# Down projection of an expert in five products a tile: rows split 112 and 64, one scaling moved to ScalarE

## What was changed

The 176 rows are taken as 112 and 64. The 112 keep their three products. For the 64, the low part of the hidden rows is stored in partitions 64 to 127 under the high part, and the weights of these 64 rows are loaded twice, so that one product of 128 rows gives high times high and low times high; one more of 64 rows gives high times low. VectorE's subtraction for a hidden tile becomes two instructions. The scaling of the second tile's result goes from VectorE to ScalarE, behind the down weights' high copy and ahead of the next hidden tile's high copy. The weights of the down projection come by three transfers (128, 64 and 64 rows) instead of one of 176 rows. The branch for experts with over 256 rows is changed alike and left out here.

```diff
@@ -17,7 +17,8 @@
 PAIRS = 4
 KC = 2
 E, F, TOPK = 32, 176, 6
-FH = F // 2
+FA = 112
+FB = F - FA
 FS = 2 * F
 FS_CHUNKS = [(0, 128), (128, 128), (256, 96)]
 TOKENS = B * P
@@ -123,7 +124,7 @@
         wsd = sb("wsd", [P, 3, T])
 
         wgu, at = carve(arena[:, :], 0, RING, KC, 2 * F)
-        wd = carve(arena[:, :], at, RING, 2, T)[0][0:FH]
+        wd = carve(arena[:, :], at, RING, 2, T)[0]
         tok_a = sb("tok_a", [P, YR, TILES], U32)
 
 
@@ -136,7 +137,7 @@
         h, at = carve(probs_flat, at, TILES, F)
         hs, at = carve(probs_flat, at, 2, FS)
         sgs, at = carve(probs_flat, at, 2, FS)
-        slotT, hT = sgs[:, 0, 0:T], hs[0:FH, 0, 0:2 * P]
+        slotT, hT = sgs[:, 0, 0:T], hs[:, 0, 0:2 * P]
         slot, _ = carve(xs_flat, 0, RING, TILES, ROW)
 
 
@@ -144,10 +145,8 @@
         wgu_r, at = carve(parts_a[:, :], at, 2, 2, KC, 2 * F)
         wd_at = at
         wd_r, _ = carve(parts_a[:, :], at, 2, 2, 2, T)
-        wd_r = wd_r[0:FH]
         slotT_lo, at = carve(parts_b[:, :], 0, 2, TILES * KC * P)
         hT_r, _ = carve(parts_b[:, :], at, TILES, 2, 2 * P)
-        hT_r = hT_r[0:FH]
 
         wsgu_r, wsd_r = sb("wsgu_r", [P, 2, 2, KC, FS], F32R), sb("wsd_r", [P, 2, 3, T], F32R)
         hsT_r, _ = carve(parts_a[:, :], wd_at, 2, 2, 3 * P)
@@ -224,7 +223,10 @@
         def load_weights(eng, e, r, done):
             eng.dma_start(wgu[:, r, :, 0:F], of_expert(w_gate, e, "e (c p) f -> e p c f", p=P)).then_inc(done, 16)
             eng.dma_start(wgu[:, r, :, F:2 * F], of_expert(w_up, e, "e (c p) f -> e p c f", p=P)).then_inc(done, 16)
-            eng.dma_start(wd[:, r, :, :], of_expert(w_down, e, "e (c p) n -> e p c n", p=FH)).then_inc(done, 16)
+            down_rows = w_down[e] if isinstance(e, int) else w_down[bass.ds(e, 1)].rearrange("a f n -> (a f) n")
+            eng.dma_start(wd[:, r, 0, :], down_rows[0:P, :]).then_inc(done, 16)
+            for half in range(2):
+                eng.dma_start(wd[half * FB:(half + 1) * FB, r, 1, :], down_rows[FA:F, :]).then_inc(done, 16)
 
         def load_slots(eng, e, r, n, t0, done):
             rows = slot_dram.rearrange("(e c) w -> e c w", c=SLOTS)[:, 0:CAP, :]
@@ -516,9 +518,8 @@
                 pe.wait_ge(s_h[t], e + 1)
                 if e >= 1:
                     pe.wait_ge(s_hTl[t], e)
-                for c in range(2):
-                    last = pe.transpose(bank[4 + t][0:FH, c * P:(c + 1) * P], h[:, t, c * FH:(c + 1) * FH], ident)
-                last.then_inc(s_hps[t], 1)
+                pe.transpose(bank[4 + t][:, 0:P], h[:, t, 0:P], ident)
+                pe.transpose(bank[4 + t][0:FB, P:2 * P], h[:, t, FA:F], ident).then_inc(s_hps[t], 1)
 
             def down(e, r, t):
                 if t == 0:
@@ -527,11 +528,11 @@
                 pe.wait_ge(s_hTl[t], e + 1)
                 if e >= 1:
                     pe.wait_ge(s_ys[t], e)
-                for c in range(2):
-                    last = three_passes(bank[6 + t][:, 0:T],
-                                        (hT_r[:, t, 0, c * P:(c + 1) * P], wd_r[:, r % 2, 0, c, :],
-                                         hT_r[:, t, 1, c * P:(c + 1) * P], wd_r[:, r % 2, 1, c, :]), c == 0, c == 1)
-                last.then_inc(s_y[t], 1)
+                y_ps = bank[6 + t][:, 0:T]
+                three_passes(y_ps, (hT_r[0:FA, t, 0, 0:P], wd_r[0:FA, r % 2, 0, 0, :],
+                                    hT_r[0:FA, t, 1, 0:P], wd_r[0:FA, r % 2, 1, 0, :]), True, False)
+                pe.matmul(y_ps, hT_r[:, t, 0, P:2 * P], wd_r[:, r % 2, 0, 1, :], start=False, stop=False)
+                pe.matmul(y_ps, hT_r[0:FB, t, 0, P:2 * P], wd_r[0:FB, r % 2, 1, 1, :], start=False, stop=True).then_inc(s_y[t], 1)
 
             pe.wait_ge(s_h_s, B)
             pe.wait_ge(s_hTl_s, B)
@@ -700,7 +699,7 @@
             z_high(2)
 
             def gate_up_high(e, r, par):
-                act.wait_ge(s_w_in[r], e // RING * 48 + 48)
+                act.wait_ge(s_w_in[r], e // RING * 80 + 80)
                 if e >= 2:
                     act.wait_ge(s_gu[TILES - 1], e - 1)
                 act.copy(wgu_r[:, par, 0, :, :], wgu[:, r, :, :]).then_inc(s_gh, 1)
@@ -729,7 +728,7 @@
                 act.wait_ge(s_hps[t], e + 1)
                 if e >= 1:
                     act.wait_ge(s_y[t], e)
-                act.copy(hT_r[:, t, 0, :], bank[4 + t][0:FH, 0:2 * P]).then_inc(s_hTh[t], 1)
+                act.copy(hT_r[:, t, 0, :], bank[4 + t][:, 0:2 * P]).then_inc(s_hTh[t], 1)
 
             def slots_high(e, par):
                 act.wait_ge(s_xps, e + 1)
@@ -743,6 +742,12 @@
                 act.copy(wd_r[:, r % 2, 0, :, :], wd[:, r, :, :]).then_inc(s_dh, 1)
 
             slots_high(0, 0)
+
+            def scale_second_y(e, r):
+                act.wait_ge(s_y[1], e + 1)
+                act.wait_ge(s_added[1], e + 1)
+                w = slot[:, r, 1, R_W + e:R_W + e + 1]
+                act.activation(ysc[:, e % YR, 1, :], bank[7][:, 0:T], ACT.Copy, scale=w).then_inc(s_ys[1], 1)
 
             def expert(e, r):
                 first, final = e == 0, e == E - 1
@@ -755,11 +760,14 @@
                     gate_up_high(e + 1, (r + 1) % RING, (r + 1) % 2)
                 silu(e, 1)
                 down_high(e, r)
+                if not first:
+                    scale_second_y(e - 1, (r - 1) % RING)
                 hidden_high(e, 0)
 
             for e in range(E):
                 expert(e, e % RING)
             hidden_high(E - 1, 1)
+            scale_second_y(E - 1, (E - 1) % RING)
 
             act.wait_ge(s_flag, 1)
             n_max = act.value_load(flag[0:1, 0:1], min_val=0, max_val=TOKENS)
@@ -1062,7 +1070,9 @@
                 dve.wait_ge(s_hTh[t], e + 1)
                 if e >= 1:
                     dve.wait_ge(s_y[t], e)
-                dve.tensor_tensor(hT_r[:, t, 1, :], bank[4 + t][0:FH, 0:2 * P], hT_r[:, t, 0, :].bitcast(F32), ALU.subtract).then_inc(s_hTl[t], 1)
+                dve.tensor_tensor(hT_r[:, t, 1, 0:P], bank[4 + t][:, 0:P], hT_r[:, t, 0, 0:P].bitcast(F32), ALU.subtract)
+                dve.tensor_tensor(hT_r[FB:P, t, 0, P:2 * P], bank[4 + t][0:FB, P:2 * P],
+                                  hT_r[0:FB, t, 0, P:2 * P].bitcast(F32), ALU.subtract).then_inc(s_hTl[t], 1)
 
             def hidden(e, t):
                 dve.wait_ge(s_sg[t], e + 1)
@@ -1101,14 +1111,11 @@
                 hidden(e, 1)
                 down_low(e, r)
                 hidden_low(e, 0)
-                if not first:
-                    scale_y(e - 1, (r - 1) % RING, 1)
 
             for e in range(E):
                 expert(e, e % RING)
             hidden_low(E - 1, 1)
             scale_first_y(E - 1, (E - 1) % RING)
-            scale_y(E - 1, (E - 1) % RING, 1)
 
             dve.wait_ge(s_flag, 1)
             n_max = dve.value_load(flag[0:1, 0:1], min_val=0, max_val=TOKENS)
```

More of the change, by code:

```diff
@@ L571, in _ @@
                     pe.wait_ge(s_xl, e + (E + 1))
-                    pe.wait_ge(s_w_in[0], e * 48 + 48 * (E // RING + 1))
+                    pe.wait_ge(s_w_in[0], e * 80 + 80 * (E // RING + 1))
                     for c in range(KC):
@@ L577, in _ @@
                     pe.wait_ge(s_h[0], e + (E + 1))
-                    for c in range(2):
-                        last = pe.transpose(bank[4][0:FH, c * P:(c + 1) * P], h[:, 0, c * FH:(c + 1) * FH], ident)
-                    last.then_inc(s_hps[0], 1)
+                    pe.transpose(bank[4][:, 0:P], h[:, 0, 0:P], ident)
+                    pe.transpose(bank[4][0:FB, P:2 * P], h[:, 0, FA:F], ident).then_inc(s_hps[0], 1)
                     pe.wait_ge(s_hTl[0], e + (E + 1))
-                    for c in range(2):
-                        last = pe.matmul(bank[6][:, 0:T], hT[:, c * P:(c + 1) * P], wd[:, 0, c, :], start=c == 0, stop=c == 1)
-                    last.then_inc(s_y[0], 1)
+                    pe.matmul(bank[6][:, 0:T], hT[0:FA, 0:P], wd[0:FA, 0, 0, :], start=True, stop=False)
+                    pe.matmul(bank[6][:, 0:T], hT[0:FB, P:2 * P], wd[0:FB, 0, 1, :], start=False, stop=True).then_inc(s_y[0], 1)
         @block.scalar
@@ L770, in _ @@
                     act.wait_ge(s_hps[0], e + (E + 1))
-                    act.copy(hT, bank[4][0:FH, 0:2 * P]).then_inc(s_hTl[0], 1)
+                    act.copy(hT, bank[4][:, 0:2 * P]).then_inc(s_hTl[0], 1)
         @block.vector
```

## The program it belongs to

```python
g = jnp.einsum('ecd,edf->ecf', xe, w_gate)                       # d = 256, f = 176
u = jnp.einsum('ecd,edf->ecf', xe, w_up)
ye = jnp.einsum('ecf,efd->ecd', jax.nn.silu(g) * u, w_down)      # 176 rows contracted
y_tok = ye[flat_idx, safe_pos] * vmask
y = jnp.sum(y_tok.reshape(T, TOP_K, D) * topk_w[..., None], axis=1)
```

## The kernel as it stood

| what | value |
|---|---|
| time, median of 3 runs | 286.95 us (286.64 to 291.87) |
| profiled execution, its own time | 285.24 us |
| its span | 282.8 us |
| TensorE matmuls busy | 238.8 us (84%) |
| VectorE busy | 205.9 us (73%) |
| ScalarE busy | 169.8 us (60%) |
| GpSimd busy | 170.1 us (60%) |

### One profiled run, no edit

How to read it: one execution, slowest core, us unless ns; L and a number is a source line. 1 busy time by engine, 2 the same in 40 slices (tenths; PEclk the granted TensorE clock), 3 DMA queues, 4 the chain that set the end, 5 groups by cost and what they waited for, 6 DMA issues and landing times.

```text
span 282.8 us, 6619 instructions
## 1 busy us (share of the span) xinstructions
PE 238.8 (84%) x2084; PEld 200.1 (71%) x2084; DVE 205.9 (73%) x601; ACT 169.8 (60%) x367; POOL 170.1 (60%) x146
## 2 busy tenths in 40 slices
PE   0477999999989779989999999999999999998100
PEld 0233455555546579978999999999999999997000
DVE  2443167776557765569999999999999999997116
ACT  4356688987664563337766767767667667664000
POOL 3227032777777777001777888877876777888600
PEclk9995899999999999999999999999999999999655
DMA  6999999333335998742999999999999997556675
GB/s 193 257 390 393 371 365 339 121 131 116 141 119 171 318 333 297 229 152 79 213 268 269 268 278 267 266 262 279 262 265 263 274 264 117 69 60 72 93 228 198
DMA packets 61233, 63.97 MB, mean 226 GB/s; under 512 B 4624, under 2 KB 59536, under 8 KB 61200
## 3 DMA queue, kind: packets, MB, share of 16 engines
q1 hardware_dynamic: 49392, 47.30, 53.0%
q0 software_dynamic: 11520, 16.26, 29.1%
q10 hardware_dynamic: 288, 0.00, 0.1%
HBM read 33.40 MB, written 30.15 MB: 225 GB/s over the span
## 4 chain that ended last, share of the span: by engine, by line
PE 78%; DVE 7%; ACT 6%; DMA 4%; issue 2%; POOLq 1%; POOL 0%; SPq 0%; DVEq 0%; ACTq 0%
PE score_ps L389 27%; PE bank L389 19%; PE bank L357 8%; PE score_ps L339 6%; PE score_ps L475 5%; PE bank L520 5%; PE bank L315 4%; ACT probs L618 3%; DMA acc<-probs,tok_a 2%; PE bank L374 1%; DMA arena<-in_ctx_dram 1%; DVE probs L1141 1%; DMA probs<-acc 1%; PE bank L368 1%; DVE probs L1139 1%
## 5 line engine op out<-in xcount | busy, mean ns | idle before, releaser
L1205 POOL DMA_INDIRECT acc<-probs,tok_a x64 | 105.9, 1655 | 49.1 <-DVE tok_a L1087 23.4
L389 PE MATMUL score_ps<-parts_a 128*128 128x352 f32 x256 | 74.2, 333 | 0.4 <-issue 0.4
L389 PE MATMUL bank<-parts_a,parts_b 88*128 88x256 f32 x384 | 61.2, 296 | 1.1 <-DVE parts_b L1065 1.0
L1177 POOL DMA_INDIRECT slot_rows<-zrow,dest x48 | 47.8, 996 | 15.4 <-issue 13.9
L389 PEld LDWEIGHTS bank<-parts_a,parts_b 88*128 88x128 f32 x384 | 49.7, 191 | 1.6 <-issue 1.5
L389 PEld LDWEIGHTS score_ps<-parts_a 128*128 128x128 f32 x256 | 46.6, 188 | 0.6 <-issue 0.6
L389 PE MATMUL score_ps<-parts_a,parts_b 128*128 128x352 f32 x128 | 41.1, 321 | 0.0
L726 ACT ACTIVATE probs<-score_ps 128x176 f32<-128x176 f32 x64 | 20.3, 318 | 33.3 <-PE score_ps L389 33.3
L618 ACT ACTIVATE probs<-score_ps 128x2048 f32<-128x2048 f32 x16 | 30.0, 1877 | 10.7 <-PE score_ps L339 10.1
L1026 DVE TENSOR_TENSOR parts_a<-arena,parts_a 128x704 fp32r<-128x704 f32 x32 | 28.6, 893 | 4.5 <-ACT parts_a L706 0.8
L1080 DVE TENSOR_SCALAR probs<-bank,xs 128x256 f32<-128x256 f32 x64 | 30.3, 473 | 1.0 <-issue 0.6
(11 more groups left out here) (115 smaller groups left out, 376.9 us busy)
## 6 DMA issues: line engine op xcount, KB each, us to landing
slot_rows<-empty SPq DMA_DIRECT2D x4, 2560.0 KB, 18.8
xs<-slot_rows SPq DMA_DIRECT2D x32, 320.0 KB, 4.4
arena<-in_L_ffn_w_gate_dram SPq DMA_DIRECT2D x32, 176.0 KB
arena<-in_L_ffn_w_up_dram SPq DMA_DIRECT2D x32, 176.0 KB
arena<-in_L_ffn_w_down_dram SPq DMA_DIRECT2D x32, 176.0 KB
acc<-zero_row SPq DMA_DIRECT2D x2, 1152.0 KB
probs<-acc SPq DMA_DIRECT2D x8, 256.0 KB, 4.1
xs<-in_x_dram SPq DMA_DIRECT2D x8, 128.0 KB, 3.3
```

The lines of the kernel that those rows point to most:

```text
L389: mm = pe.matmul(ps, x_part, w_part, start=first and i == 0, stop=last and i == 2)
L1177: pool.indirect_dma_start(out=slot_dram[:, :], out_offset=bass.IndirectOffsetOnAxis(ap=dest[:, b, k:k + 1], axis=0), in_=zrow[:, b, :], in ...
L1205: pool.indirect_dma_start(out=acc_dram[r % 2][:, :], out_offset=bass.IndirectOffsetOnAxis(ap=tok_a[:, e % YR, t:t + 1], axis=0), in_=ysc[: ...
```

## Measured

The edit cost 6.8% of the run time.

| what | before | after |
|---|---|---|
| time, median of 4 runs each | 287.87 us | 305.19 us (304.11 to 306.03) |
| ratio to before | | 1.0676, 95% interval 1.063 to 1.0722 |
| span of the profiled execution | 282.8 us | 303.6 us |
| TensorE matmuls busy | 238.8 us, 2084 products and turns | 259.7 us, 2020 |
| VectorE busy | 205.9 us | 214.4 us |

The kernel is slower by 6.8%, and the forecast was 280.6 us. TensorE runs 64 products fewer and is busy 21 us longer.

What follows compares the result with a forecast made beforehand. TensorE was taken to set the pace, its 4.23 us round falling to 4.0: 0.24 us an expert times 32 is 7.7 us, less 1.3 for stalls and the start, so 6.4 us less, 280.6 us (range 278.8 to 284.6).

Steps and rivals of the forecast that it cites:

- 0.12 us a product, whatever the number of rows in the contraction; so five products instead of six save 0.12 us a tile.: TensorE's down products in the experts' stage: one product fewer a tile saves 0.24 us an expert, 7.7 us over 32.
- The scaling delays the next high copy, but that hidden tile is wanted only after the next turns and gate-up products.: ScalarE's queue: the scaling taken over from VectorE delays the next hidden tile's high copy, without holding up TensorE.
- Some 0.1 us dearer a tile by my estimate ... a net gain of about 0.27 us: VectorE, per expert: gives up one 473 ns scaling, pays some 0.1 us more a tile for split subtractions; nets about 0.27 us.
- The turns "cost the same": TensorE's turns of the hidden rows: they stay two of 128 columns, at unchanged cost.
- ScalarE has room for the scaling, at about 368 ns.: ScalarE, busy 7.05 of 10 us: takes the scaling at about the price of its 256-column copy, 368 ns.
- The way to the other side: Extra weight rows crowd DMA engines; GpSimd's adds grow 0.2 us each, round 4.3 us, about 289 us; slower by over 2%: 0.05.
- The two adds had been priced at 3.9 us: GpSimd's adds per expert: 1660 ns and mostly 0.30 us of issue each, 3.9 us for two, just under the 4.0 us round.

## Afterwards

### Why the prediction was wrong

The forecast was 280.6 us, 6.4 us less; measured were 305.19 us, 17.3 us more. The main cause is the one product of 64 rows between products of 112 and 128: taken over 128 rows, with nothing else changed, it brought the kernel back to 288.58 us.

- **"0.12 us a product, whatever the number of rows in the contraction; so five products instead of six save 0.12 us a tile."** This step failed, and it is the main cause of the outcome. 0.12 us holds among the 88-row products of before, and between products of 128 rows. With the fifth product on 64 rows between products of 112 and 128, the set of five took 0.96 us where six of 88 rows had taken 0.80, because the weight load that otherwise runs 0.11 us ahead of its product began only with it, at the step to 64 rows and at the step back. With this one product taken over 128 rows the set took 0.67 us, and 16.6 of the 17.3 us came back. With a second 64-row product beside the first the set took 0.95 us and the kernel 304.7 us, so it is the step that costs and not the product. The Trainium skill, TensorEngine Tiling (Array Packing), Key Properties, says that a change of the tiling mode drains TensorE; the list of modes above it has tiles of 64 rows and tiles of 64 columns beside the full 128 by 128. For the rows the trace agrees: 0.21 us into the 64-row product and 0.31 us out of it, where products among equals start 0.12 us apart. For the columns it shows no such gap: the turn (transposition) of the hidden rows that has 64 columns of weights starts 0.11 us behind the one with 128.
- **"The scaling delays the next high copy, but that hidden tile is wanted only after the next turns and gate-up products."** The delay was named and judged free; it wasn't. ScalarE's scaling (0.47 us) waits for the second tile's set, the copy waits for the scaling, and VectorE's two subtractions follow, so TensorE's first-tile set started 0.28 us later behind its turn, in the round read, than in the kernel before. With the scaling put back on VectorE, and nothing else, a round, one expert's time in the stream, fell from 4.91 to 4.71 us and the kernel to 300.35 us, 4.8 us less. In the kernel before the same move alone cost a wait of 0.1 us and gave 288.8 us.
- **"Some 0.1 us dearer a tile by my estimate ... a net gain of about 0.27 us" for VectorE.** The term was mis-sized. The pair of subtractions takes 0.61 us of VectorE's queue and the single one took 0.33, so 0.28 dearer a tile, 0.56 an expert, against 0.39 given up: VectorE loses 0.17 us a round. In the changed kernel TensorE's loss hides it. With the 64-row product widened, VectorE works without a gap in a round of 4.25 us, and that is why the time comes back to that of before and not below it. Putting the scaling back there lengthened the round to 4.60 us and the time to 296.05 us. The Trainium skill, VectorE: DVE Perf Modes, in its section on the TRN2 errata, says of operations that read SBUF, as these do for one of their inputs, that a fixed latency is paid per instruction, so that many small tiles pay it often. The trace agrees in part: with the second subtraction taken out, the first, of half the columns, held the queue 0.21 us and not half of 0.33. Twice 0.21 is 0.42, though, and the pair took 0.61: the rest comes from the pair itself, where each begins only when the one ahead has ended.
- **The turns "cost the same".** Right: the two turns stand 0.11 us apart (203.56 and 203.67), as before.
- **ScalarE has room for the scaling, at about 368 ns.** It had room: 6.78 of 10 us busy. The price was 474 ns. What mattered was the scaling's place in the queue, not ScalarE's load.
- **The way to the other side was named as extra weight rows that crowd the adds.** The direction came, the mechanism did not: in the changed kernel GpSimd waited 24.1 us for VectorE's token copy, between 140 and 246 us, and its adds took 1712 ns instead of 1660. Late adds set the pace only when all else is out of the way: with the 64-row product widened and VectorE's second subtraction left out, rounds of 4.0 us ran until about 167 us, then GpSimd waited for adds to land (13.7 us in all), and the time was 290.05 us. The two adds had been priced at 3.9 us, just under 4.0, by their issue and busy time, and not by their landing. Whether the extra weights delay the landing stays open.

The sum for a round: 4.23, less 0.24 for two products, plus 0.73 for the lost overlap of loads; 4.72, against 4.71 measured with the scaling put back. The wait is the difference to the 4.91 of the changed kernel, 0.20.

### What to carry to other kernels

A product saved is worth its start distance only if the stream keeps its form: when splitting a contraction unevenly, look at where the number of rows changes from one product to the next (88, 112 and 128 rows went side by side here at 0.12 us in the sets; 64 did not), and pad a short part with rows that already lie there (64 more rows cost nothing here, the step cost 0.36 us a set; the padding must add nothing that matters, here the low rows times the low weights). Look at the loads' starts beside the products' starts: where a load begins together with its product and the product stands far behind the one ahead, the overlap is gone. Where several engines are within a few per cent of the round, as VectorE (4.25 us with the product widened) and the adds' landing were here, a gain on the first of them must be priced on each of the others, by the distances of starts in their queues and not by busy time.

### What the runs showed that was not expected

- 64 columns of weights made no such step: the turn with 64 columns (L522) starts 0.11 us behind the one with 128, and its load runs ahead of it (203.56 for 203.67). Only the 64 rows of the contraction did it.
- VectorE's first subtraction takes 0.21 us of its queue when the wide subtraction follows it (203.69 to 203.90 in the run without the second one), but 0.30 us when the second follows, which reads partitions 0 to 63 and writes 64 to 127; and that one takes 0.31 us itself. Both show 0.28 us busy: each begins only when the one ahead has ended (204.08 and 0.29, then 204.39; 0.28 more, then 204.70 for the wide subtraction), where the next behind the wide one starts 0.08 us before its end (204.70 and 0.69, then 205.31). Whether the shift of partitions is the reason was not tried.
- 64 products fewer, and TensorE's busy time rose from 238.8 to 259.7 us: such a product shows 380 ns instead of 280, so the busy time covers the gaps at the step.
